# A two-layer graph network on eight cores: new orders for all engines and a new bank table

### Which function is being tuned?

```python
h = relu(layernorm(x))                                   # x: 512 x 384
q, k, v = heads(h @ Wq + bq), heads(h @ Wk + bk), heads(h @ Wv + bv)      # 12 heads of 32
s = q @ k.T / sqrt(32) + beta * adj
x = x + merge(softmax(where(adj > 0, s, -9e15)) @ v)
h = relu(layernorm(x))
for layer in range(2):
    a = softmax(h @ h.T / sqrt(384)) * adj
    a = a / (a.sum(-1) + 1e-10)
    ctx = (a * upper) @ (h @ Wl.T + bl) + diag(a) * (h @ Ws.T + bs) + (a * lower) @ (h @ Wr.T + br)
    h = relu(layernorm(ctx) * g + b)
x = x + h
```

### What does the change do?

Every number in `SLOTS`, `LAGS` and `HELD` is replaced by another. The code that emits instructions is untouched: each engine has the same instructions with the same operands apart from bank numbers and the places of the buffers for work that goes by DMA, in another order. Which engine does a piece is also as before. The numbers come from a search with a model of the engines' times, in which VectorE's instructions that work from SBUF and GpSimd's instructions don't run at the same time. The core of the diff:

```diff
-put("cx", 0, 68.12, 69.58, 72.6, 73.82, 92.42, 95.01, 98.95, 107.64)
-put("ex", 0, 58.67, 58.67, 59.29, 61.51, 79.21, 80.15, 82.23, 86.78)
-put("h1", 0, -195.16, -130.13, -130.11, -129.49)
+put("cx", 0, 68.59, 71.23, 72.84, 73.14, 89.5, 93.17, 94.88, 99.33)
+put("ex", 0, 62.19, 62.57, 62.57, 62.57, 80.27, 80.65, 80.65, 85.82)
+put("h1", 0, -147.28, -116.99, -114.97, -87.15)
...
-put("qk", 0, -107.54, -37.05, -22.65, -0.9, 8.8, 10.9)
+put("qk", 0, -78.21, -76.46, -62.5, -0.67, -0.67, 16.24)
...
-put("wd", 1, 146.55, 148.02, 152.07, 153.96, 265.51, 310.22, 325.55, 348.76)
-put("wt", 1, 137.56, 142.25, 142.57, 148.21, 249.01, 284.93, 286.47, 318.76)
+put("wd", 1, 137.46, 137.46, 146.69, 147.02, 192.82, 211.28, 232.97, 270.55)
+put("wt", 1, 132.23, 133.66, 136.89, 141.54, 185.65, 193.86, 218.11, 239.81)
...
 LAGS = {
...
-    "pool": {"fo": (-1.54, -12.41), "la": (-0.4, -1.19), "mk": (-7.8, -11.69), "ot": (-2.79, -1.12),
-        "pr": (-1.4, 10.24), "tu": (1.2, -1.7), "vs": (0, -0.1), "wd": (-7.17, -2.03), "wm": (-2.02, 1.1),
-        "wt": (0.9, 0.9), "wv": (-12.08, 0)},
+    "pool": {"fo": (-7.91, -16.11), "la": (-0.39, 0.03), "mk": (-15.01, -0.28), "ot": (-0.43, -0.06),
+        "pr": (1.23, 5.32), "tu": (1.2, 0.5), "vs": (0, 3.64), "wd": (4.01, -10.37), "wm": (-1.03, 1.1),
+        "wt": (0.9, 0.9), "wv": (10.3, 0)},
...
-HELD = {"cx": 1.37, "h1": 3.06, "ot": 1.84, "pr": 1.83, "pv": 1.79, "qk": 4.7, "tu": 2.01, "u": 1.19, "v": 2.82, "wt": 2.11, "xt": 1.66}
+HELD = {"cx": 0.85, "h1": 1.16, "ot": 0.21, "pr": 1.03, "pv": 0.79, "qk": 2.07, "tu": 0.84, "u": 1.23, "v": 0.8, "wt": 1.05, "xt": 1.11}
```

More of the change, by code:

```diff
@@ L104, in put @@
         SLOTS[kind, b, first + k] = round(100 * slot)
-put("ad", 0, 10.7)
-put("co", 0, -384.37)
-put("cx", 0, 68.12, 69.58, 72.6, 73.82, 92.42, 95.01, 98.95, 107.64)
-put("ex", 0, 58.67, 58.67, 59.29, 61.51, 79.21, 80.15, 82.23, 86.78)
-put("fo", 0, 91.02, 102.63, 120.05, 127.25)
-put("h1", 0, -195.16, -130.13, -130.11, -129.49)
[L113 to L121, removed]
-put("qk", 0, -107.54, -37.05, -22.65, -0.9, 8.8, 10.9)
-put("rw", 0, -26.83)
@@ L124 @@
[L124 to L163, removed]
@@ L164 @@
-put("wd", 1, 146.55, 148.02, 152.07, 153.96, 265.51, 310.22, 325.55, 348.76)
-put("wt", 1, 137.56, 142.25, 142.57, 148.21, 249.01, 284.93, 286.47, 318.76)
-put("xt", 1, 108.1, 111.67, 122.99, 122.99, 161.68, 179.54, 185.29, 189.83)
-LAGS = {
[11 rows of a table removed]
+put("ad", 0, 35.38)
+put("co", 0, -159.64)
+put("cx", 0, 68.59, 71.23, 72.84, 73.14, 89.5, 93.17, 94.88, 99.33)
+put("ex", 0, 62.19, 62.57, 62.57, 62.57, 80.27, 80.65, 80.65, 85.82)
+put("fo", 0, 85.4, 107.26, 113.52, 120.02)
+put("h1", 0, -147.28, -116.99, -114.97, -87.15)
@@ new lines @@
+put("la", 0, -525.17, -462.39, -363.66, -313.19, 44.62, 49.92, 52.86, 54.81, 69.14, 72.76, 73.48, 73.6, 91.73,
+    97.3, 98.31, 107.24)
+put("lb", 0, -383.37, -338.83, -221.03, -158.24, 48.91, 49.57, 55.96, 56.03, 70.19, 72.35, 73.33, 73.87, 93.64,
+    97.63, 100.94, 112.12)
+put("mk", 0, -164.58, -141.65, -141.65, -18.8)
+put("ot", 0, 13.03, 13.72, 23.1, 25.42, 28.74, 33.39, 35.39, 41.57, 41.57, 46.1, 50.21, 50.21)
+put("pr", 0, 54.92, 57.35, 57.35, 57.35, 59.91, 59.91, 62.79, 62.79, 63.48, 64.22, 64.38, 65.45, 74.55, 75.24,
+    75.24, 76.45, 81.01, 82.3, 82.3, 82.3, 84.47, 84.59, 85.51, 87.7)
@@ new lines @@
+put("pv", 0, 10.53, 12.86, 19.6, 19.6, 26.49, 26.49, 34.37, 39.61, 39.61, 45.04, 47.63, 47.63)
+put("qk", 0, -78.21, -76.46, -62.5, -0.67, -0.67, 16.24)
+put("rw", 0, -97.1)
+put("tu", 0, 2.61, 2.78, 4.16, 4.72, 5.41, 9.03, 9.1, 9.1, 9.1, 9.67, 13.32, 13.32, 13.32, 14.74, 14.74, 16.83,
+    16.83, 20.01, 20.01, 21.34, 21.34, 21.7, 22.42, 24.22, 24.22, 27.77, 29.49, 29.49, 30.41, 30.74, 32.26,
+    33.29, 33.29, 34.47, 34.58, 37.68, 37.68, 37.68, 40.59, 42.75, 42.75, 43.23, 44.88, 44.95, 46.22, 46.91,
+    46.91, 46.91)
@@ new lines @@
+put("u", 0, 60.9, 60.9, 61.29, 62.58, 76.68, 76.68, 76.93, 79.39)
+put("v", 0, -60.49, 1.09, 5.03, 8.4)
+put("vs", 0, -45.18, 96.31, 454.15, 508.41)
+put("wd", 0, 60.19, 63.07, 68.8, 69.5, 84, 84, 85.57, 88.75)
+put("wl", 0, -353.39, -199.12, -132.54, -63.23, -13.19, -2.04, first=3)
+put("wm", 0, -194.51, -113.2)
+put("wm", 0, -21.81, 7.28, 25.47, 25.47, 30.33, 58.54, first=3)
+put("wr", 0, -89.44, -87.8)
+put("wt", 0, 63.73, 67.46, 67.46, 69, 84.4, 87.28, 88.6, 91.46)
+put("wv", 0, -205.32)
+put("x1", 0, -393.72)
@@ new lines @@
+put("xt", 0, 52.64, 55.5, 57.92, 57.92, 73.07, 73.55, 75.5, 75.5)
+put("ad", 1, 441.03)
+put("cx", 1, 137.91, 146.8, 149.11, 152.4, 222.43, 254.38, 292.68, 327.23)
+put("en", 1, 118.81, 124.67, 126.5, 140.61, 169.36, 176.7, 183.65, 187.72)
+put("ex", 1, 119.3, 119.3, 122.26, 124.69, 161.87, 162.84, 171.98, 192.73)
+put("fo", 1, 291.52, 313.12, 408.24, 421.69)
+put("h1", 1, 16.73, 18.04, 18.04, 20.93)
+put("la", 1, -35.88, -34.45, -4.83, 5.45, 90.05, 101.7, 109.07, 116, 145.27, 150.74, 154.11, 155.88, 236.68,
+    285.94, 299.75, 353.81)
@@ new lines @@
+put("lb", 1, 9.31, 9.88, 11.26, 14.59, 93.28, 102.55, 110.59, 113.43, 145.67, 148.04, 152.68, 152.93, 250.53,
+    319.15, 392.36, 422.94)
+put("mk", 1, 30.27, 41.59, 41.59, 52.46)
+put("mm", 1, 35.24, 39.4, 43.91, 49.06)
+put("ot", 1, 65.86, 65.86, 71.97, 76.51, 78.29, 85.55, 85.55, 88.93, 88.93, 97.87, 102.39, 110.5)
+put("pr", 1, 103.48, 105.83, 114.05, 114.05, 115.22, 116.77, 116.77, 120.33, 127.04, 127.34, 127.92, 135.4,
+    155.05, 156.51, 156.51, 158.04, 162.04, 169.23, 173.7, 173.7, 185.05, 186.8, 189.4, 196.12)
@@ new lines @@
+put("pv", 1, 63.03, 63.03, 69.21, 69.21, 73.9, 79.92, 80.91, 86.72, 87.8, 90.97, 101.33, 101.33)
+put("qk", 1, 23.53, 24.8, 28.85, 32.58, 36.98, 44.51)
+put("tu", 1, 50.45, 50.45, 51.52, 52.71, 53.9, 54.78, 54.78, 56.82, 56.83, 56.99, 58.59, 58.59, 63.41, 63.41,
+    63.43, 63.43, 65.63, 65.79, 65.79, 68.74, 70.37, 70.37, 70.69, 75.06, 75.06, 75.06, 75.3, 75.3, 76.6,
+    79.08, 80.94, 81.86, 81.86, 81.86, 83.06, 84.57, 86.79, 86.79, 86.79, 87.13, 89.33, 89.33, 89.81, 90.7,
+    96.27, 96.27, 96.27, 96.78)
@@ L181 @@
+put("u", 1, 122.94, 122.94, 125.01, 125.01, 159.86, 159.86, 159.86, 164.97)
+put("v", 1, 51.58, 52.36, 53.77, 53.77)
+put("vs", 1, 56.62, 57.77, 57.77, 58.07)
+put("wd", 1, 137.46, 137.46, 146.69, 147.02, 192.82, 211.28, 232.97, 270.55)
+put("wt", 1, 132.23, 133.66, 136.89, 141.54, 185.65, 193.86, 218.11, 239.81)
+put("xt", 1, 99.57, 109.08, 115.44, 118.93, 151.18, 155.99, 156.51, 157.36)
+LAGS = {
[11 rows of a table added]
 }
-HELD = {"cx": 1.37, "h1": 3.06, "ot": 1.84, "pr": 1.83, "pv": 1.79, "qk": 4.7, "tu": 2.01, "u": 1.19, "v": 2.82, "wt": 2.11, "xt": 1.66}
+HELD = {"cx": 0.85, "h1": 1.16, "ot": 0.21, "pr": 1.03, "pv": 0.79, "qk": 2.07, "tu": 0.84, "u": 1.23, "v": 0.8, "wt": 1.05, "xt": 1.11}
```

### What did one profiled run look like?

How to read it: one execution, slowest core, us unless ns; L and a number is a source line. 1 busy time by engine, 2 the same in 40 slices (tenths; PEclk the granted TensorE clock), 3 DMA queues, 4 the chain that set the end, 5 groups by cost and what they waited for, 6 DMA issues and landing times.

```text
span 301.5 us, 7512 instructions; the slowest of 8 cores (297.4 to 301.5 us)
## 1 busy us (share of the span) xinstructions
PE 272.4 (90%) x2675; PEld 174.9 (58%) x2675; DVE 269.8 (90%) x696; ACT 184.1 (61%) x439; POOL 164.8 (55%) x206
## 2 busy tenths in 40 slices
PE   6988978999999799989999997999989989999880
PEld 2634656677675456556666664667656655566450
DVE  3689999989799997999999999999977999859986
ACT  1447977999998777477786596892532730336300
POOL 4699990239725797546456133687561543414562
PEclk9999999999999999999999999999999999999996
DMA  6990022048612701250453124158310000000002
GB/s 160 280 296 31 4 78 80 3 127 290 181 37 59 153 2 35 38 54 19 84 92 72 37 23 86 37 64 147 126 53 2 0 3 0 0 3 0 2 8 96
DMA packets 34821, 21.60 MB, mean 72 GB/s; under 512 B 26208, under 2 KB 32608, under 8 KB 34656
## 3 DMA queue, kind: packets, MB, share of 16 engines
q1 hardware_dynamic: 33632, 19.67, 27.5%
q10 hardware_dynamic: 1152, 1.45, 1.7%
HBM read 13.24 MB, written 1.57 MB: 49 GB/s over the span
## 4 chain that ended last, share of the span: by engine, by line
DVE 41%; PE 37%; issue 9%; DMA 5%; POOL 3%; SPq 3%; ACT 1%; DVEq 0%; ACTq 0%
PE ps L550 11%; PE ps L556 10%; DVE sp L833 7%; PE ps L624 6%; PE ps L666 5%; DMA adj_mix<-in_weights 5%; DVE u_sb L985 3%; PE ps L611 3%; DVE xn L885 3%; DVE ln_st L864 3%; DVE hf L1013 3%; DVE xn L1037 2%; DVE wt L1025 2%; DVE xn L882 2%; DVE xn L889 2%
## 5 line engine op out<-in xcount | busy, mean ns | idle before, releaser
L695 ACT ACTIVATE sp<-sp,neg_max 128x512 f32<-128x512 f32 x96 | 69.9, 736 | 11.6 <-DVE neg_max L833 11.1
L550 PE MATMUL ps<-w,ht 128*128 128x384 f16 x432 | 74.1, 326 | 0.7 <-DVE v_nat L951 0.7
L833 DVE CUSTOM_DVE_ANT_0 sp<-ps,maskb 128x512 f32<-128x512 f32 x96 | 63.5, 683 | 1.8 <-PE ps L666 1.4
L550 PEld LDWEIGHTS ps<-w,ht 128*128 128x128 f16 x432 | 41.9, 98 | 26.8 <-DVE v_nat L951 1.1
L1115 POOL TENSOR_TENSOR w<-hf,w 128x384 f16<-128x384 f32 x32 | 31.5, 997 | 46.5 <-ACT w L786 46.5
L556 PE MATMUL ps<-ident,sp 128*128 128x128 f32 x288 | 38.4, 276 | 2.2 <-ACT sp L695 1.4
L556 PEld LDWEIGHTS ps<-ident,sp 128*128 128x128 f32 x288 | 32.0, 141 | 10.4 <-issue 6.4
L711 ACT ACTIVATE pt<-ps 128x512 f32<-128x512 f32 x59 | 33.3, 613 | 5.5 <-PE ps L556 4.9
L1136 POOL TENSOR_TENSOR x_res<-x_res,o_n 128x128 f32<-128x128 f32 x24 | 11.7, 497 | 29.3 <-DVE o_n L964 29.3
L651 PE MATMUL ps<-w,wt 128*128 128x384 f16 x144 | 26.8, 326 | 0.2 <-issue 0.2
L786 ACT ACTIVATE w<-hf 128x384 f16<-128x384 f32 x32 | 16.0, 519 | 17.1 <-DVE hf L1013 17.1
(11 more groups left out here) (103 smaller groups left out, 539.0 us busy)
## 6 DMA issues: line engine op xcount, KB each, us to landing
u_sb<-in_weights SPq DMA_DIRECT2D x4, 576.0 KB, 7.2
adj_mix<-in_adj SPq DMA_DIRECT2D x2, 1024.0 KB, 6.8
row_t<-in_rows SPq DMA_DIRECT2D x1, 1920.0 KB, 11.1
adj_mix<-in_weights SPq DMA_DIRECT2D x3, 576.0 KB, 5.6
out<-x_res SPq DMA_DIRECT2D x8, 192.0 KB, 1.9
maskb<-in_adj SPq DMA_DIRECT2D x4, 256.0 KB, 10.2
maskb<-in_adj ACTq DMA_DIRECT2D x4, 256.0 KB, 3.0
pt<-in_weights SPq DMA_DIRECT2D x2, 384.0 KB, 11.4
```

The source lines that it names most:

```text
L550: last = nc.tensor.matmul(dst, left(c, a), right(c, b), start=(n == 0), stop=(n == len(terms) - 1))
L695: nc.scalar.activation(sp[:, r, :], sp[:, r, :], ACT.Exp, bias=neg_max[:, n:n + 1], scale=-1.0, accum_out=z_att[:, n:n + 1]).then_inc(expe ...
L833: nc.vector.tensor_tensor_reduce(sp[:, r, :], ps[:, SCORE_BANKS[n % G], :], maskb[:, t, :], -SCORE_SCALE, BIG, ALU.add, ALU.min, neg_max[: ...
```

### How fast was the old version?

| | us |
|---|---|
| time, median of 3 runs | 305.51 |
| lowest and highest | 302.15, 309.25 |
| the profiled execution: its time | 303.2 |
| its span on the slowest core, core 1 | 301.5 |
| spans of the eight cores | 297.4 to 301.5 |
| PE busy | 272.4 (90%) |
| ScalarE busy | 184.1 (61%) |
| granted TensorE clock, mean of a core | 0.986 to 0.994 |

### What was expected?

VectorE and TensorE together were taken to bound the kernel; 4 to 5 us from VectorE and 1 us from fewer TensorE waits, less some GpSimd cost, gave about 5.5 us off 305.5: 300 us, range 292 to 308 (8 in 10).

### Did it help?

Faster: a run takes 4.9% less time than it did.

The changed kernel takes 289.63 us (median of 4 runs, 288.64 to 290.91) against 305.84 us for the kernel before measured beside it. The ratio is 0.951, with a 95% interval of 0.942 to 0.961: 4.9% faster.

The account below looks back on a forecast made before the run.

Parts of the forecast that it names:

- The mechanism that the prediction named: VectorE's SBUF-only instructions run long while GpSimd works; an order keeping the two apart shortens them by perhaps 9 us.
- the long cases: Same VectorE SBUF instruction varies in time, first normalisation 478 ns median to 2,497 at most; put down to GpSimd working simultaneously.
- An excess of some 13 us in three groups: Mean less short form in first normalisation, inverse-root scaling and denominator: 6.5 + 2.7 + 3.8 us, perhaps 9 avoidable.
- about half of the saving shows in the time: VectorE is 41% of the chain and TensorE, nearly as full, sets the rest: 4 to 5 us off the time.
- TensorE's waits for VectorE at the scores: Waits at the score products are only 4.1 us, so little more than 1 us can come from them.
- The term of 1 us for fewer waits: Another 1 us may come off the time from fewer TensorE waits.
- a new bank table: Assumes banks held about half as long; if real evictions come later, TensorE stops at taken banks and in-order engines pass that on.
- holding GpSimd's instructions back costs some: Delaying GpSimd's instructions costs some time, unsized, as GpSimd is on the chain for only 3%.
- The 312 us: Kernel time if evictions come later than the new bank table assumes; slower by over 2% had chance 0.13.

### Why was the prediction wrong?

The main cause of the outcome: in the kernel before, VectorE's instructions that work from SBUF alone stood still while GpSimd read SBUF, and the new orders keep most of these pairs apart. VectorE's busy time fell from 269.8 to 254.5 us with the same instructions, and the kernel went from 305.8 to 289.6 us (4.9% by the ratio of the two, some 15 us). The number that shows the cause comes from the kernel before with its orders untouched: with memsets, which only write, in the place of GpSimd's instructions for low halves (the f16 remainders of values that are split in two for the matrix products) and for the diagonal blocks of the graph weights, it took 289.0 us. It still took 289.7 us when the memsets were lengthened until GpSimd was busy 163 us, about as in the kernel before (165 us).

The mechanism that the prediction named was the right one, and both of its sizes were too small: 9 us saved on VectorE, and half of that in the time. Either one set right alone would have given 296 to 297 us, which is within the range; it took both to leave it.

- **That the long cases are GpSimd working at the same moment: right.** In the kernel before, 6 of the 16 first normalisations (the inputs less their mean, times the inverse root of the variance) took 0.87 us or more, up to 2.50, where the median is 0.48; each of the six overlaps a GpSimd instruction in the timelines. Instructions of VectorE that read PSUM kept their length: the score masking took 63.5 us in total before and after.
- **An excess of some 13 us in three groups, of which perhaps 9 can be avoided: too small.** The three groups that were read (first normalisation, scaling with the inverse root, denominator) gave back 8.9 us (32.9 us before, 24.0 after), which is what was forecast; the 9 of 13 had no row behind them, so that agreement is in part luck. But the sum stopped there, and this is one of the two steps that failed. Three more groups gave 7.1 us: the adjacency product 2.2, the division of the weights 2.2 and the diagonal blocks 2.7. The trace of the kernel before showed them too, with means (832, 715 and 509 ns) well above the shortest of each group (677, 486 and 278). VectorE as a whole lost 15.3 us, not 9.
- **That about half of the saving shows in the time, since VectorE is 41% of the chain (of the work that ended last): the other step that failed.** The share of the chain was taken for the yield. With 17.9 us of VectorE time put into the changed kernel, the kernel took 305.0 us, 15.4 more, or 0.86 for one; with 17.2 us taken out of the kernel before by the memsets, it took 15.4 less, or 0.90 for one. The change itself took 15.3 us from VectorE and, at the ratio of 0.951, 15 us from the time. (These are the busy times of the slowest core of each run; over all eight cores the change took 13.6 us from VectorE and 13.1 us from the span on average.) TensorE was 90% busy, but much of its idle time was what VectorE's delays had made: between 100 and 200 us it was busy 92.4 us before and 100.0 after, with VectorE at 96.2 and 95.2, and with those GpSimd instructions of the kernel before replaced by memsets TensorE's idle time fell from 29.1 to 16.1 us. The reading is that, while the two alternate in short pieces, a delay of either passes to the other; that TensorE was nearly as full did not hide half of it. Where fewer delays were left, less showed: the same memsets in the changed kernel spared VectorE 5.0 us and the time 3.3 us, or 0.67 for one.
- **That TensorE's waits for VectorE at the scores are only 4.1 us, so there is little more to gain: misleading.** They did fall, to 1.1 us. But this is only the first row of the list of TensorE's waits. All its rows together fell from 20.3 to 9.5 us, those behind VectorE alone from 11.4 to 3.1, and TensorE's idle time fell by 11.4 us. The term of 1 us for fewer waits was read from a fifth of them. It is also no term beside VectorE's saving: most of these waits are how that saving reaches the end.
- **That a new bank table, which assumes that PSUM banks are held half as long, may cost: a real danger that didn't come about.** The table made with the new numbers suits the new orders. It was the old one that did harm there: the changed orders with the bank table made from the old numbers took 301.4 us, so about 12 us of the gain were lost with nothing else changed. TensorE was idle 7.7 us longer than in the changed kernel, with waits for banks of 1.84 and 1.80 us among them; its other waits were not followed back one by one. How much the new table alone would do for the old orders stays open, as the engines would wait for each other in a circle; the gain doesn't need it, since the old orders with the old table reached 289.0 us with the memsets. The 312 us that the prediction gave for this danger had no sum behind it.
- **That holding GpSimd's instructions back costs some: no such cost is seen.** TensorE's waits for GpSimd's low halves went from 2.3 us to none in its list, and GpSimd's share of the chain from 3% to 1%. No run takes this cost by itself.
- **Left over for better orders of TensorE as such:** at most 2.7 us, the distance between 289.0 and 286.3 us that the old and the new orders take with the memsets in both, and VectorE is busy 3.1 us less in the second.

With hindsight, the 16 us of the six groups at the measured yield of 0.9 are 14 us, and 291 us for the kernel. From the trace of the kernel before alone, mean less shortest over the six groups is some 21 us; the prediction's share of 9 in 13 makes that about 15, and the yield of 0.9, which only the runs gave, 13 us and 292 us: an estimate.

### What carries over to other kernels?

Look at the spread within a VectorE group, not only at its mean: a maximum several times the median in groups that work from SBUF alone, with groups that read PSUM steady beside them, was the sign here of GpSimd at work at the same moment. Mean less minimum over all such groups, and not over the worst three, is the sum at stake. Don't take an engine's share of the chain for the part of a saving that shows: here, where two in-order engines feed each other, 0.90 of 17.2 us showed where VectorE had 41% of the chain, and 0.86 of 17.9 us where it had 9%. Nor is that a fixed number. With the new orders and a bank table made from the old holding times, VectorE was busy 13.1 us less than in the kernel before and the kernel was only 3 us faster, as TensorE waited for banks instead. So make orders and bank table together.

### What did the runs show of the hardware that was not expected?

- A GpSimd instruction that only writes SBUF left VectorE's instructions with two SBUF inputs alone. With GpSimd's low halves and diagonal blocks replaced by memsets of about the same duration in all, the product with the adjacency matrix went from 832 to 683 ns on average, and its longest from 1,283 to 693 ns, though memsets ran beside 12 of the 16. The denominator went from 400 to 196 ns; its one long case left, of 750 ns, ran beside a low half of the values, which still read SBUF. The section "Who interferes with whom" of the page "SBUF — State Buffer" of the Trainium skill says this of two-input instructions, and by that rule the trace agrees.
- A small VectorE instruction is held up like a large one: the denominator has one element per partition and takes 0.16 us, yet 753 ns at the longest in the kernel before and 748 ns in the changed one, both times while GpSimd made a low half. The delay goes the other way as well: a low half of GpSimd's that takes 0.91 us undisturbed took 1.20 us where an adjacency product had started 0.25 us ahead of it, and that product kept its 0.68 us (at 238 us of the kernel before).
- Instructions of VectorE with one SBUF tensor as input collide as well, and with memsets too: the first normalisation took 2.50 us beside a GpSimd instruction of 2.37, and the division of the weights, 0.49 us undisturbed, took 0.67 us where a memset had started 0.03 us ahead of it. Of the kernel before with the memsets, GpSimd and then VectorE:

```profile
268.62 0.42 POOL L1080 MEMSET w<- 128x384 f16 x1
```

```profile
268.65 0.67 DVE L999 TENSOR_SCALAR u_sb<-u_sb,u_inv 128x512 f32<-128x512 f32 x1
```

- One case doesn't fit a pair of ports that is held for a whole instruction. In the row below, the second normalisation starts at 105.89 us and takes 0.87 us, longer than its median of 0.48, but it ends 1.10 us ahead of the GpSimd instruction that started 0.05 us after it, which takes the 1.92 us that it also takes elsewhere. So VectorE was held for a part of that instruction only; the measurement stands against the rule that the section "Who interferes with whom" of the page "SBUF — State Buffer" of the Trainium skill gives, and why is open. Of the kernel before, VectorE (both normalisations in one row) and then GpSimd:

```profile
104.58 2.17 DVE L882 TENSOR_SCALAR xn<-x_res,ln_mv,ln_rs 128x384 f32<-128x384 f32 x2
```

```profile
105.94 1.92 POOL L1095 TENSOR_SCALAR hs<-maskb 128x512 f32<-128x512 f32 x1 [0.19 <-POOL maskb L1101]
```
